# Decoder layer on one core: gate and up products of the FFN made two tasks with their own waits

## What was changed

`gate_up` becomes `gate_product` and `up_product`, which stand one directly after the other wherever `gate_up` stood. The gate product waits for the last silu (the reader of `pg`), the up product for the last `hid` (the reader of `pu`). The silu waits for the gate product alone, and for the `hid` that read its half of `gate_silu` two units back; `hid` waits for the silu and for the up product. The up product of unit 0 also waits for the copy that read `pu` in the batch before. The first exponential of batch 0 waits for the third weight copy.

```diff
             def gate(b, u):
-                act.wait_ge(gu_ready, 4 * b + u + 1)
+                act.wait_ge(gate_ready, 4 * b + u + 1)
+                wait(act, h_ready, 4 * b + u - 1)
...
                 if q == 0:
                     wait(act, o_ready, 2 * b)
+                    if b == 0:
+                        act.wait_ge(int_ready, 3)
...
-            def gate_up(b, u):
-                j, nb = u // 2, u % 2
+            def gate_product(b, u):
                 if u == 0:
                     if isinstance(b, int) and b == 0:
                         pe.wait_ge(dve_setup, 5)
                     pe.wait_ge(xqts_ready, b + 1)
                     wait(pe, raw_ready[2], 2 * b)
+                wait(pe, sil_ready, 4 * b + u)
+                ffn_product(pg, wg_q, u, gate_ready)
+
+            def up_product(b, u):
+                if u == 0:
+                    pe.wait_ge(xqts_ready, b + 1)
+                    wait(pe, hqts_ready, 2 * b)
                 wait(pe, h_ready, 4 * b + u)
-                for dst, w in ((pg, wg_q), (pu, wu_q)):
-                    for g in range(G):
-                        last = mm(dst[:, :], xq_t[:, g, j * P:(j + 1) * P], w[:, g, nb * 512:(nb + 1) * 512],
-                                  start=g == 0, stop=g == G - 1)
-                last.then_inc(gu_ready, 1)
+                ffn_product(pu, wu_q, u, up_ready)
+
+            def ffn_product(dst, w, u, ready):
+                j, nb = u // 2, u % 2
+                for g in range(G):
+                    last = mm(dst[:, :], xq_t[:, g, j * P:(j + 1) * P], w[:, g, nb * 512:(nb + 1) * 512],
+                              start=g == 0, stop=g == G - 1)
+                last.then_inc(ready, 1)
...
-                if s[3]: gate_up(s[3][0], 0)
+                if s[3]: gate_product(s[3][0], 0)
+                if s[3]: up_product(s[3][0], 0)
...
                 dve.wait_ge(sil_ready, 4 * b + u + 1)
+                dve.wait_ge(up_ready, 4 * b + u + 1)
```

More of the change, by code:

```diff
@@ L279, in build @@
         xqts_ready = sem("xqts_ready")
-        gu_ready = sem("gu_ready")
+        gate_ready = sem("gate_ready")
+        up_ready = sem("up_ready")
         sil_ready = sem("sil_ready")
@@ L1022, in body @@
                 if s[1]: queries(s[1][0], 0)
-                if s[3]: gate_up(s[3][0], 1)
+                if s[3]: gate_product(s[3][0], 1)
+                if s[3]: up_product(s[3][0], 1)
                 if s[2]: score(s[2][0], s[2][1], 5)
@@ L1027, in body @@
                 if s[2]: score(s[2][0], s[2][1], 7)
-                if s[3]: gate_up(s[3][0], 2)
+                if s[3]: gate_product(s[3][0], 2)
+                if s[3]: up_product(s[3][0], 2)
                 if s[1]: keys_values(*s[1])
                 if s[2]: maxima_transpose(s[2][0])
-                if s[3]: gate_up(s[3][0], 3)
+                if s[3]: gate_product(s[3][0], 3)
+                if s[3]: up_product(s[3][0], 3)
                 if s[2]: shifted(s[2][0], s[2][1], 0)
```

## The computation

```python
def _bitlinear(x, w):
    return jnp.einsum('bsi,oi->bso', _act_quant(x), _weight_quant(w))
gate = jax.nn.silu(_bitlinear(x, w_gate))     # 256 -> 1024
up = _bitlinear(x, w_up)                      # 256 -> 1024
return _bitlinear(gate * up, w_down)          # 1024 -> 256
```

## The kernel as it stood

| | |
|---|---|
| median of 3 runs | 1200.25 us (1197.37 to 1200.41) |
| profiled execution | 1196.21 us, span 1194.5 us, granted clock 0.959 |
| busy, share of the span | PE 89%, PEld 67%, DVE 85%, ACT 73%, POOL 45% |
| steady part | about 134 to 1055 us, one batch each 33.5 us |

### One profiled run, no edit

One profiled execution on the slowest core, in us unless ns is written; L12 is line 12 of the kernel. 1 busy time (PEld: TensorE's weight loads), 2 busy tenths in 40 slices (PEclk: granted clock), 3 DMA queues, 4 the chain that ended last, 5 costly groups with the idle time before them and its releaser, 6 DMA issues. The chain is left out here.

```text
span 1194.5 us, 20953 instructions
## 1 busy us (share of the span) xinstructions
PE 1068.2 (89%) x6434; PEld 804.1 (67%) x6466; DVE 1011.2 (85%) x2441; ACT 877.0 (73%) x1590; POOL 535.3 (45%) x1142
## 2 busy tenths in 40 slices
PE   2557999999999999999999999999999999998774
PEld 2336777677777777777777777777777777766551
DVE  2666899999999999999999999999999999986432
ACT  4246777787888777787888777787888777786644
POOL 4244455454445555454445555454445555443200
PEclk8778999999999999999999999999999999998975
DMA  6000111111100111111110111111110111100000
GB/s 219 18 24 3 23 25 32 32 32 33 32 24 13 33 33 32 32 32 32 32 29 8 34 32 33 32 31 33 32 31 6 33 32 34 32 14 12 12 9 18
DMA packets 83108, 36.89 MB, mean 31 GB/s; under 512 B 54837, under 2 KB 82485, under 8 KB 82997
## 3 DMA queue, kind: packets, MB, share of 16 engines
q1 hardware_dynamic: 82997, 35.56, 11.2%
HBM read 24.62 MB, written 8.39 MB: 28 GB/s over the span
## 5 line engine op out<-in xcount | busy, mean ns | idle before, releaser
L909 PE MATMUL pb<-q_t,k_blk 128*128 128x256 f32 (+1 forms) x640 | 182.8, 388 | 5.0 <-ACT m_t L686 3.5
L668 ACT ACTIVATE gate_silu<-pg,gate_scale 128x512 f32<-128x512 f32 x128 | 88.2, 689 | 99.6 <-PE pu L955 99.6
L920 PEld LDWEIGHTS pb<-v_blk,p_t 128*128 128x128 f32 (+1 forms) x1280 | 149.4, 193 | 9.6 <-ACT p_t L694 9.6
L920 PE MATMUL pb<-v_blk,p_t 128*128 128x34 f32 (+2 forms) x1280 | 153.1, 277 | 2.1 <-ACT p_t L694 2.1
L501 POOL TENSOR_TENSOR mneg<-zeros,mv 128x2 f32<-128x2 f32 x96 | 18.7, 195 | 297.9 <-DVE mv L1079 297.9
L909 PEld LDWEIGHTS pb<-q_t,k_blk 128*128 128x128 f32 (+1 forms) x640 | 100.7, 188 | 45.7 <-ACT p_t L694 9.6
L1087 DVE SCALAR_TENSOR_TENSOR mix<-dx,vec,x_t 128x256 f32<-128x256 f32 x192 | 110.3, 615 | 20.9 <-POOL dx L564 20.9
L1271 DVE TENSOR_REDUCE m_pad<-pb 128x4 bf16<-128x308 f32 x256 | 117.2, 469 | 4.4 <-PE pb L890 4.2
L694 ACT ACTIVATE p_t<-pb 128x512 f32<-128x512 f32 (+1 forms) x160 | 95.2, 595 | 34.4 <-PE pb L910 34.1
L1209 DVE TENSOR_TENSOR hid<-gate_silu,pu 128x512 f32<-128x512 f32 x128 | 87.4, 683 | 20.6 <-ACT gate_silu L668 17.2
L611 ACT ACT_TABLE_LOAD x74 | 94.9, 1283 | 1.4
(11 more groups left out here) (177 smaller groups left out, 2804.3 us busy)
## 6 DMA issues: line engine op xcount, KB each, us to landing
x_t<-xt SPq DMA_DIRECT2D x32, 256.0 KB, 2.8
x_tok<-x SPq DMA_DIRECT2D x32, 256.0 KB, 3.2
out<-outb SPq DMA_DIRECT2D x32, 256.0 KB, 3.4
ctx_t<-ctxt SPq DMA_DIRECT2D x32, 77.0 KB, 3.2
w_sb<-wts SPq DMA_DIRECT2D x8, 256.0 KB, 7.8
v_blk<-v_sb SPq DMA_DIRECT2D x128, 9.6 KB
hid<-wg SPq DMA_DIRECT2D x1, 1024.0 KB, 6.3
hid_int<-wu SPq DMA_DIRECT2D x1, 1024.0 KB, 8.4
```

Of the source, the lines that this page charges most:

```text
L668: sc.activation(gate_silu[:, u % 2, :], pg[:, :], ACT.Silu, scale=gate_scale[:, u // 2:u // 2 + 1]).then_inc(sil_ready, 1)
L909: mm(dst, k_blk[p][:, g, cols], q_t[p][:, g, :], start=True, stop=False)
L920: last = mm(pb[j][:, c0:c0 + NHEAD[n] * VW], p_t[0:k, q, s, j * P:(j + 1) * P], v_blk[p][0:k, g, n, 0:NHEAD[n] * VW], start=q == 0 and s == 0,
```

## Timing with the edit

Run time went down by 0.84%.

| | before | after |
|---|---|---|
| median | 1199.39 us (4 runs, 1197.37 to 1200.41) | 1189.53 us (4 runs, 1187.25 to 1191.62) |
| profiled execution | 1196.21, span 1194.5 | 1187.25, span 1185.5 |

The ratio is 0.9916, 95% interval 0.9893 to 0.9939: faster by 0.8%, 9.9 us. A second set of six runs of the changed kernel gave 0.9914 (0.9887 to 0.9941). Forecast were 1190.7 and 9.55 us. The sum came out close, but partly by luck: the steady term was too high and the tail terms together too low, and the errors nearly cancel. One run of the kernel before (2755.06 us) and one of its variant in experiment 6 (1863.65 us) lie far outside the rest, and the ratios leave them out (without it the median of experiment 6 is 1202.56).

What follows compares the result with a forecast made beforehand. TensorE was taken to pace the steady part, a chain of dependent steps the end. Terms 1.4 + 5.25 + 2.2 + 0.7 = 9.55 us off the median 1200.25 gave 1190.7 us, range 1183 to 1198.

Steps and rivals of the forecast that it cites:

- Part 1: Steady batches: the 0.39 us stall before gate 2 goes, but keys/values wait for `q_sb`; 0.05 a batch kept, 1.4 us.
- rival A: Steady batches: keys/values not held by `q_sb`, so the whole 0.39 is kept, 11.3 us in all, 1180.8; chance 0.08.
- Part 2: Last batch: the chain of four units at half clock shortens by 5.25 us, bounds 4.3 and 6.8.
- Parts 3 and 4: Batch 30: silus and gate 3 come sooner, 2.2 us; batch 29: the stall before gate 1 goes, 0.7 us.
- Rival B: No difference: the clock falls at other points once the tail is denser, eating the gain; 1197, chance 0.13.
- Part 5: Waits and increments added in each batch on TensorE, ScalarE and VectorE cost nothing visible: 0.
- C: Slower: added waits are instructions that cost issue time, 22.4 us at 0.05 each; 1213, chance 0.07.
- D: In ScalarE's order steady silus 3 and 0 stand behind copies and gain nothing; already in the sum, no separate chance.

Runs made afterwards that it cites:

- experiment 6: Query copies in the other order (`q_sb` first, squares then made from it) in the kernel before, without the change: 1203.08 us (12 runs), ratio 1.0025.
- query-copy kernels: ScalarE's query copies reordered, `q_sb` first: in the changed kernel 1180.68 us, ratio 0.9821; in the kernel before 1203.08 us, ratio 1.0025.
- single-edit kernels: One edit alone in the kernel before: only the silu early, 1196.7 us, ratio 0.996; only the gate product early, 1195.19 us, ratio 0.9964.

## Looking back

### Why the prediction was right, by its steps

**Part 1, steady stall (1.4 us, bounds 0 and 2.6): the mechanism right, the size 0.** What is late next was named rightly: keys/values, for `q_sb`. The 0.05 of gain a batch rested on a hand-over of 0.05, taken from VectorE to the gate product's load. The one that mattered was 0.11 in the profile before and after, so `q_sb` already released keys/values at the same moment before the change, and the whole 0.39 was lost to it. The prediction had read this 0.11 (rival A) and did not use it in the term. It is not the engine that makes the difference: ScalarE's silu to the gate product's load took 0.05 too (silu 0 ends at 1162.14, load at 1162.19). The two query-copy kernels show it: with either wait left the period is 33.5 to 33.6, and only with both gone does it fall to 33.07.

**Part 2, last batch (5.25 us, bounds 4.3 and 6.8): 5.61.** The order of events was as worked out: `hid` 0 and 1 bound by up products, `hid` 2 by the row maximum, and `hid` 0 to `hid` 1 1.89 (worked out 1.84). From the first silu to the last `hid` it is 6.11, about 6.5 expected. The 0.36 on top of the term goes with TensorE's clock, which rose inside the chain: gate 2 took 0.80 for its two products in place of 1.03, and from up 2 on a pair takes 0.60. Before the change it stood at 0.50 from 1162 to 1185.6. By the Trainium skill ("TensorE: Matmul & The Clock Gate", Part 1) activity releases the throttle; the trace agrees in direction: the granted clock was 0.50 in this chain before and 0.72 after. The time falls between the 7.57 of half clock and the 6.05 of full clock. In both single-edit kernels, whose units are 2.7 apart, the clock stayed at half through all four units.

**Parts 3 and 4, batches 30 and 29 (2.2 and 0.7 us).** Batch 29 at the same granted clock of 1.00: 33.28 (second profile of before) to 32.60, 0.68, as worked out. For batch 30 the order of events was right. From batch 29's `m_t` to batch 30's it took 32.86 before and 31.45 after, 1.41 less where 0.87 was worked out; from there to the last batch's first gate product 27.52 became 25.44, 2.08 less where some 1.3 was. That is 3.49 for 2.2, but with the clock mixed in: right behind `m_t` TensorE ran at half clock before (its shifted scores take 1.06 a pair) and at full clock after (0.59). No pair of profiles has batch 30 at one clock, so the size of this term stays open.

**Sum.** For the tail 8.15 was worked out. Measured from batch 28's `m_t` to the end: 125.74, 129.33 and 125.77 before, mean 126.9; 114.64 and 114.43 after and 118.63 with the added waits, mean 115.9; so 11.0. For the steady part 1.4 was worked out, and 0 measured. In the first pair of profiles the tail shrank by 11.10: 3.08 in batch 29 (0.7 worked out; the other 2.4 is half-clock time that this profile of the kernel before had and its second did not), 3.49 in batch 30, 5.61 in the last batch, less 1.08 behind it, where the clock cost time and the prediction had no term. The start took 2.10 more, so the spans differ by 9.0.

That 9.55 comes so near to the measured 9.9 is therefore luck in part. The steady term was high by 1.4, the tail low by some 3, and the start gave some back. The tail's excess goes with the granted clock, which I held fixed; I had read half clock from the rows only around batch 30 and at the end, and missed it in batch 29. Rival B had the clock as a loss only; it was a gain on the whole, with one loss, behind the last `hid`. How much of its shift the change causes (through denser products) and how much is where the half-clock stretches happen to fall, three profiles of one kernel and two of the other don't settle.

**Part 5, added waits (0): right,** for twice as many more.

**Rivals.** A (the 0.39 kept) is out for this change and true once `q_sb` is out of the way. C is out. D was wrong about silu 0 in the steady part: it had 0.36 us of idle time before it (658.93 before) and has none after, where it follows the transposed copy. Nothing came of it, since `hid` 0 stands behind VectorE's scan in both.

### What to carry to other kernels

When a stall of the bounding engine is removed, look for the next wait on the same queue and measure the margin between the two. Here two waits let TensorE go on at almost the same moment; removing one gained nothing, removing both 0.46 us a batch. So the pair must be tried. Splitting a joint "ready" into one per consumer paid where the work is a chain, in the last steps of the software pipeline: each of the two hand-overs (silu early, gate product early) took off about 0.7 us a unit there. Cost a hand-over with the row of the same receiving instruction, not with the nearest one (0.05 and 0.11 here). And where a few microseconds are at stake, take more than one profile of each kernel before a stretch's time is put down to the change.

### What the runs showed that I had not expected

The same VectorE instruction, `mix` (L1087 before, L1104 after), changes its duration with its place: in 134 to 1055 us it took 632 ns on average before and 671 after, 605 with both the change and the reordered copies and 743 with the reordered copies alone.
```profile
L1087 DVE SCALAR_TENSOR_TENSOR mix<-dx,vec,x_t 128x256 f32<-128x256 f32 x166 | 98.4, 632 | 0.0
```
```profile
L1088 DVE SCALAR_TENSOR_TENSOR mix<-dx,vec,x_t 128x256 f32<-128x256 f32 x167 | 117.5, 743 | 0.0
```
The first row is of the kernel before, the second of the same kernel with the reordered copies. There a pair of them takes 2.28 us beside GpSimd's `qb` and `qab` products, 1.53 in the kernel before, and 0.88 for the last pair of the batch in both. What makes the difference was not tried by itself.

The start of the run, with the same instructions, took 129.3 to 132.1 us in three profiles of one kernel, and the last stretch 57.2 to 62.2 with granted clocks of 0.68 and 0.61. Nearly all of the scatter between these profiles lies in these two ends; 28 steady periods agree to 0.2 us (939.51, 939.66, 939.62).
